# An adaLN block with a routed feed-forward: addresses from a byte view, the expert's number read earlier, 28 unread matmuls

## What was changed

1. `neurons` and `features` slice a view of W1 and W2 in bytes (`W1_8`, `W2_8`) and take the slice as float16 again. The register part becomes one product, and each address one addition.
2. The expert number of tile c + 1 is read by `read_expert` right behind `turn_slots(c + 1)`, in front of `down(c - 1)`, and no longer at the head of `gate_up(c + 1)`.
3. `keep_busy` issues matmuls whose results nobody reads: twelve of 512 columns from a buffer of ones ahead of `mod_columns`, seven and five around the last norm behind the router's table, four behind the first `turn_slots`. GpSimd writes the ones first of all.
4. ScalarE asks for the modulation weights before the condition.

```diff
+        W1_8, W2_8 = W1[:].bitcast(U8), W2[:].bitcast(U8)
+        ones16 = xn2[1][:, 0:D].bitcast(F16)
...
+            def keep_busy(n, weights, of):
+                for _ in range(n):
+                    pe.matmul(bank[3][:], weights, of, start=True, stop=True)
+
+            pe.wait_ge(s["ones_ok"], 1)
+            keep_busy(12, ones16[:, 0:P], ones16)
             pe.wait_ge(s["cond_ok"], 1)
             pe.wait_ge(wmod_in[0], 16)
...
+            pe.wait_ge(s["hi_ok"], 1)
+            pe.wait_ge(s["row_lo_ok"], B)
+            keep_busy(7, ident16[:], W1_16[:, 0:4 * P])
             norm(3, W2_OF)
+            keep_busy(5, ident16[:], W1_16[:, 0:4 * P])
...
             def neurons(e, part, kc, of):
-                return W1_16[:, bass.ds(e * 2 * W1_EXP + part * W1_EXP + kc * W1_ROW + of, P)]
+                at = part * W1_EXP + kc * W1_ROW + of
+                return W1_8[:, bass.ds(e * (2 * W1_EXP * HALF_BYTES) + at * HALF_BYTES, P * HALF_BYTES)].bitcast(F16)
 
             def features(e, part, fc):
-                return W2_16[:, bass.ds(e * 2 * W2_EXP + part * W2_EXP + fc * D, D)]
+                at = part * W2_EXP + fc * D
+                return W2_8[:, bass.ds(e * (2 * W2_EXP * HALF_BYTES) + at * HALF_BYTES, D * HALF_BYTES)].bitcast(F16)
...
+            def read_expert(c):
+                expert[c] = pe.value_load(tile_ei[0:1, c:c + 1], min_val=0, max_val=E - 1)
+
             def gate_up(c):
 
-                e = expert[c] = pe.value_load(tile_ei[0:1, c:c + 1], min_val=0, max_val=E - 1)
+                e = expert[c]
...
             turn_slots(0)
+            keep_busy(4, ident16[:], W1_16[:, 0:4 * P])
             pe.wait_ge(s["tile_ok"], 1)
+            read_expert(0)
...
                 gate_up(c)
                 if not last(c):
                     turn_slots(c + 1)
+                    read_expert(c + 1)
...
+            sc.dma_start(wmod_sb[:, 0:DC * 2 * D], wmod[:, 0:DC * 2 * D]).then_inc(wmod_in[0], 16)
             sc.dma_start(cond_raw[:], cond).then_inc(s["cond_in"], 16)
-            sc.dma_start(wmod_sb[:, 0:DC * 2 * D], wmod[:, 0:DC * 2 * D]).then_inc(wmod_in[0], 16)
...
+            po.memset(ones16, 1.0).then_inc(s["ones_ok"], 1)
             po.memset(half_neg[:], -0.5).then_inc(s["half_ok"], 1)
```

More of the change, by code:

```diff
@@ L14 @@
 F16 = mybir.dt.float16
+U8 = mybir.dt.uint8
+HALF_BYTES = 2
 BF16 = mybir.dt.bfloat16
@@ L330, in layer @@
         names = """const_in small_in cond_in rotf_in rott_in win_in wout_in bkv_in modgate_out ga_in scale_out scale_in scales_ok gates_out
-            half_ok veps_ok veps2_ok ident_ok cond_ok modA_done modA_ok modrow_done raw_ok modgate_ok plus_ok modB_done modB_ok modrow_ok dchain
+            half_ok veps_ok veps2_ok ident_ok ones_ok cond_ok modA_done modA_ok modrow_done raw_ok modgate_ok plus_ok modB_done modB_ok modrow_ok dchain
             halves_ok stat_ok rstd_ok xn_ok t_done hT_ok hTout_ok kv_done q_done kvsb_ok
@@ L738, in gate_up @@
                             mm = pe.matmul(bank[2 + n][:, col:col + P],
-                                           neurons(e, part, kc, of), half[:, kc * P:(kc + 1) * P], start=(k == 0), stop=(k == len(terms) - 1))
+                                           neurons(e, part, kc, of), half[:, kc * P:(kc + 1) * P],
+                                           start=(k == 0), stop=(k == len(terms) - 1))
                     mm.then_inc(s["gu_done"], 1)
```

## What the kernel has to compute

```python
mod = (_silu(L0_c) @ L0_wmod).reshape(L0_c.shape[0], 6, 1, -1)
h = _layernorm(x) * (1 + ca) + sa
x = x + ga * attn(h)            # sum over tokens of feature_map(K) * V, times Q, times W_out
h = _layernorm(x) * (1 + cb) + sb
logits = xt @ router_w.T        # top 2 of 8 experts, their weights normed to sum 1
for e in range(E):
    gate = jax.nn.silu(xt @ Wg[e].T)
    up = xt @ Wu[e].T
    out = out + gate * up @ Wd[e].T * comb[:, e:e + 1]
x = x + gb * out
```

## The kernel as it stood

| | us |
|---|---|
| median of 3 runs | 299.12 (298.08 to 299.69) |
| the profiled execution | 298.38 |
| its span | 296.4 |
| busy: TensorE, VectorE, ScalarE, GpSimd | 213.2, 180.9, 160.6, 114.6 |

### Profiler output for the unedited kernel

The page is one execution under the profiler, slowest core; times in us unless marked ns, Lnnn a source line. Parts: engine busy times, 40 slices in busy tenths (PEclk is TensorE's granted clock), DMA queues, the critical chain, the costliest instruction groups (busy, mean ns, idle before and its releaser), DMA issues.

```text
span 296.4 us, 6888 instructions
## 1 busy us (share of the span) xinstructions
PE 213.2 (72%) x2352; PEld 184.3 (62%) x2352; DVE 180.9 (61%) x464; ACT 160.6 (54%) x281; POOL 114.6 (39%) x149
## 2 busy tenths in 40 slices
PE   1889989897611767767769777777777777777760
PEld 1526867796511766656757666676677777766650
DVE  2268499979899478755845675697444434344340
ACT  2225998987646356775745777773333333333120
POOL 1038756760008020724552172455433444442222
PEclk9999989799555779999998999999999999999796
DMA  7995157285314543745461452322322222231111
GB/s 273 334 416 219 56 191 229 54 278 189 107 35 141 197 145 123 252 97 154 125 189 33 121 159 55 56 53 41 71 55 55 53 56 55 55 55 18 20 15 20
DMA packets 15203, 35.97 MB, mean 121 GB/s; under 512 B 1920, under 2 KB 9472, under 8 KB 15172
## 3 DMA queue, kind: packets, MB, share of 16 engines
q1 hardware_dynamic: 8416, 24.00, 23.6%
q0 software_dynamic: 5152, 9.05, 15.5%
q10 hardware_dynamic: 1604, 2.51, 2.3%
HBM read 30.42 MB, written 6.17 MB: 123 GB/s over the span
## 4 chain that ended last, share of the span: by engine, by line
PE 45%; issue 23%; DMA 9%; ACT 9%; DVE 8%; POOL 2%; POOLq 1%; ACTq 0%; DVEq 0%
PE bank L738 23%; PE bank L765 11%; DMA out<-shared,dest_i 4%; PE bank L547 4%; ACT W L808 3%; DMA x<-token_rows,source_i 3%; PE bank L536 2%; ACT W L815 2%; DMA W<-in_wmod 2%; PE bank L710 1%; ACT W L821 1%; PE bank L493 1%; PE bank L502 1%; DVE W L1258 1%; POOL rows L1430 1%
## 5 line engine op out<-in xcount | busy, mean ns | idle before, releaser
L738 PE MATMUL bank<-x,W 128*128 128x128 f16 x1518 | 93.1, 224 | 45.0 <-issue 45.0
L738 PEld LDWEIGHTS bank<-x,W 128*128 x1518 | 89.8, 101 | 50.6 <-issue 50.6
L1466 POOL DMA_INDIRECT out<-shared,dest_i x23 | 36.5, 1586 | 107.0 <-DVE shared L1333 103.1
L949 ACT ACTIVATE x<-bank,unscale 128x256 f32<-128x256 f32 x69 | 32.5, 473 | 83.0 <-PE bank L738 81.5
L1312 DVE SCALAR_TENSOR_TENSOR shared<-bank,unscale,x 128x256 f32<-128x256 f32 (+1 forms) x92 | 37.9, 417 | 62.4 <-ACT x L949 61.1
L1019 DVE SCALAR_TENSOR_TENSOR W<-staged,w_scale_bits,W 128x1408 f16<-128x1408 f32 (+1 forms) x24 | 42.0, 1750 | 1.2 <-ACT W L815 0.7
L815 ACT ACTIVATE W<-staged,w_scale_bits 128x1408 f16<-128x1408 f32 (+1 forms) x24 | 36.0, 1498 | 4.5 <-DVE w_scale_bits L1000 3.1
L808 ACT ACTIVATE W<-staged 128x1408 bf16<-128x1408 f32 (+1 forms) x24 | 33.7, 1404 | 0.0
L765 PE MATMUL bank<-W,shared 128*128 x204 | 24.2, 272 | 0.5 <-issue 0.5
L765 PE MATMUL bank<-W,xn 128*128 x187 | 23.5, 282 | 0.5 <-issue 0.5
L1430 POOL DMA_INDIRECT rows<-token_rows,source_i x12 | 14.2, 1184 | 20.4 <-DVE source_i L1264 17.0
(11 more groups left out here) (173 smaller groups left out, 294.4 us busy)
## 6 DMA issues: line engine op xcount, KB each, us to landing
staged<-in_w SPq DMA_DIRECT2D x16, 704.0 KB, 5.7
staged<-in_w SPq DMA_DIRECT2D x8, 768.0 KB, 4.3
x<-in_x SPq DMA_DIRECT2D x4, 256.0 KB, 9.2
W<-in_wmod SPq DMA_DIRECT2D x2, 512.0 KB, 8.8
token_rows<-mod_rows ACTq DMA_DIRECT2D x1, 1024.0 KB
out<-x SPq DMA_DIRECT2D x4, 256.0 KB, 4.4
token_rows<-rows SPq DMA_DIRECT2D x4, 256.0 KB, 2.2
W<-in_w_in ACTq DMA_DIRECT2D x1, 896.0 KB, 7.3
```

Of the source, the lines that this page charges most:

```text
L738: mm = pe.matmul(bank[2 + n][:, col:col + P], neurons(e, part, kc, of), half[:, kc * P:(kc + 1) * P], start=(k == 0), stop=(k == len(terms ...
L949: sc.activation(sig[:, n * PIECE:(n + 1) * PIECE], bank[2 + n][:, 0:PIECE], ACT.Silu, scale=unscale[c % 4][:, 0:1]).then_inc(s["sig_ok"], 1)
L1466: po.indirect_dma_start(out, bass.IndirectOffsetOnAxis(dest_i[:, j:j + 1], 0), y_sb[r], None, bounds_check=last_row, oob_is_err=True, comp ...
```

## A guess before measuring

The sequencer's address work was taken to bound the tile loop. Tile 1 at 100.1, tile 12 at 183, tile 22 at 243, end at 260.5; execution 262.5, median 0.74 above: 263 us, range 256 to 275.

## Measured

New time over old: 0.900, so faster.

The changed kernel takes **269.45 us** in the median (266.84 to 270.72), the kernel before 299.12: a ratio of 0.900, 95% interval 0.893 to 0.907. The forecast was 263, its range 256 to 275. The profiled execution of after took 266.84 us with a span of 264.7. Ratios to the kernel before compare the fast executions of both, medians are of all; the profiled executions of `e2_read` and `e8_unread_alone` are slow ones, 2% above the lowest time of their kernels, and no total is read from them.

The account below looks back on a forecast made before the run.

Parts of the forecast that it names:

- The sequencer as the bound: Tile loop: TensorE's sequencer prepares addresses for 3.9 us a tile, 1.9 open; the change gains 1.81 us a tile.
- the late period: Time per tile in tiles 12 to 22: 5.99 us instead of 7.80, bounds 5.76 and 6.50.
- The router: Behind the router: shorter address work and unread matmuls start tile 1 1.65 + 1.3 + 2.7 = 5.6 us earlier.
- T1: Start of tile 1's gate-up: at 100.1 us from the span's start instead of 106.23.
- The middle stage: Tiles 1 to 11, which also prepare weights of experts 4 to 7: 83 us instead of 92.8, bounds 66 and 93.
- T12: Start of tile 12's gate-up: at 183 us from the span's start, where it was 199.04.
- the to and fro: Tiles 1 to 11: VectorE and ScalarE hand work back and forth, 20.1 us per three tiles, 6.7 a tile.
- two late gathers: Tiles 1 to 11: one gather late through late results, one late as now in tile 6, 3 us each.
- TensorE bounding every tile: Rival, tile loop: all 21 periods are 5.99 us, total 246; chance 0.10.
- The middle stage keeping its pace: Rival, tiles 1 to 11: shorter tiles shrink the gathers' lead, misses keep 92.8 us, total 273; chance 0.17.
- The read staying open: Rival, tile loop: the 0.74 us read and some address instructions show, period 6.7, total 270; chance 0.10.
- A slower weight load through the byte view: Rival, gate-up: matmuls stand 83 us/1000 apart instead of 58 ns, 38 us more, total 301; chance 0.03.

Follow-up runs that it names:

- e2_read: Kernel before with only the read of the expert's number moved in front of down; old addresses, no unread matmuls, old load order: 297.6 us, ratio 0.992.
- e8_unread_alone: Kernel before with only the 28 unread matmuls and the new order of the loads; addresses and read as before: 301.4 us, ratio 0.997.
- e1_bytes: Changed kernel with only the byte view kept: read behind down, no unread matmuls, old load order: 268.6 us, ratio to before 0.902.
- e6_six_read_behind: Changed kernel with six buffers for gathered rows instead of four and the read behind down again: 256.63 us, ratio to before 0.859.
- e3_no_unread: Changed kernel without the unread matmuls and with the loads in their old order: 273.75 us, ratio to before 0.916.
- e7_six_no_unread: Changed kernel with six buffers for gathered rows, without the 28 unread matmuls, loads in their old order: 259.72 us, ratio to before 0.868.
- e5_six_again: Changed kernel with six buffers for gathered rows instead of four, gathers issued six tiles ahead, a repeat on another chip: 259.66 us, ratio 0.867.
- e11_low_twice: Changed kernel with six row buffers, VectorE taking each low half in tiles 2 to 10 twice: 270.88 us in one execution.
- e9_gather_first: Changed kernel, four row buffers, with the gather of tile j + 4 issued ahead of the scatter of tile j: 263.94 us, ratio to before 0.873.

## Review

### Why the forecast came out 6 us low

**The sequencer as the bound: right.** Both halves behave as the count of instructions says. What I had wrong is the worth of the second part: I priced the moved read at 0.23 us open in front of down and never asked what the byte view alone would leave. Read and eight instructions, 1.9 us, fit behind down; the lower bound of 5.76 that I gave the period is what `e1_bytes` and `e6_six_read_behind`, with the read behind down, reach in some of their late tiles. The open time in front of down is 0.13, so the late period is 5.89 and not 5.99.

The Trainium skill, "DMA: Bandwidth & Descriptors", section "Latency and other measured facts", gives a `tensor_load` a floor of about 600 ns. No record of the read here is that long: 298 ns in front of down, 404 behind it. From its start to the address work behind it, with its range check between, it is 0.6 to 0.8 us (226.9 to 227.5, 229.2 to 230.0).

**The router: right in the sum, T1 at 99.74 against 100.1, by parts that were partly wrong.** Tile 0's gate-up started at 94.76 (forecast 95.5) and took 3.86. But I credited the unread matmuls with the clock of tile 1 too, 1.6 us. With the short address work, which no longer leaves 3.18 us of idle time, tile 1 is at full clock without them as well (3.84 us in `e3_no_unread` and `e7_six_no_unread`).

**The middle stage: the term that was mis-sized.** Of the 83 us that I had from T1 to T12, 74 were the to and fro at 6.7 a tile, 3 the extra work of tiles 10 and 11, and 6 two late gathers: one as in the kernel before, and one made late by the extra work. The first two terms are right: 20.1 us for three tiles forecast, 20.34 measured once the gathers are out of the way, and 76.8 to 77.1 us for the whole stretch. The late gathers are mis-sized. Three came late, with waits of 4.23, 2.77 and 2.51 us, and behind the first two the clock fell; taking them away saves 8.7 to 9.0 us, not 6. The step that failed is my reading of *one* miss in the chain. The gathers of tiles 4 and 10 took as long to issue in the kernel before, 2.32 and 2.40 us; tiles of 8 us covered that. I wrote that shorter tiles shrink the lead, as a rival, and then counted the misses of the long tiles in the sum.

That the three cost no more than that shows against `e5_six_again`: the long periods are 15.1 us longer than the same tiles there, but the tiles behind them, up to T12, are 6.4 shorter (6.74, 6.83, 6.46, 5.89, 6.01 and 7.48 against 6.96, 7.34, 6.95, 7.33, 6.96 and 10.22). I take it that VectorE and ScalarE catch up while TensorE waits for rows; no run tests this by itself. Some went past T12: tiles 12 and 13 took 7.14 and 7.57 us, where I had 5.99, 2.7 us more than forecast; TensorE waits there 1.20 us for a low half of VectorE and 0.75 for the rows of tile 14. The late period, 0.1 shorter, gave 0.7 of that back. In all the profiled execution is 4.3 us above the sum; the other 2.1 are the median, which lies 2.6 us above that execution and not 0.7 as before.

**The rivals.** TensorE bounding every tile (246) is out: without late gathers the tiles still take 6.78 us, and `e11_low_twice` lengthens them. The middle stage keeping its pace (273) had the right mechanism and too large a size: 85.8 us, not 92.8. The read staying open (270) came nearest in time and is wrong. A slower weight load through the byte view is wrong: gate-up takes 3.85 us as before.

### What to carry to other kernels

Before counting on shorter tiles, list every transfer with its lead, not those that are late now: lead minus gain should say which will be late (no run here tried that). Two changes that attack one idle gap should be priced one without the other; here one of them held all of it. And unread work that is to keep a clock up has to be tried together with the change that closes the gap behind it: in tile 0 it helped only there.

### What the runs showed of the hardware that was not expected

**GpSimd was held while VectorE took a low half.** The slow gathers above are one case: that of tile 4 starts at 114.57, in the middle of a low half on VectorE (113.69 to 115.36, reading two operands from SBUF), and takes 2.36 instead of 1.07 us. In both kernels every gather of the loop that starts within a low half takes 2.3 to 2.5 us. In the kernel before these three end 0.95 us behind the low half; in the changed one 1.55, and there VectorE goes on without a pause to three subtractions that also read two operands from SBUF. `e9_gather_first` is the experiment: the gather, issued ahead of the low half, takes 1.03, and the scatter that now meets it 3.52. The up to 4 us lost ahead of the table are the other. On GpSimd the first step of the last key norm, and VectorE's low half of the same moment, in `e1_bytes` and then in `e3_no_unread`:

```profile
61.06 0.21 POOL L1411 TENSOR_SCALAR ksq<-ksq 128x2 f32<-128x2 f32 x1
...
61.59 1.68 DVE L1035 SCALAR_TENSOR_TENSOR W<-staged,w_scale_bits,W 128x1408 f16<-128x1408 f32 x1
```

```profile
62.06 1.58 POOL L1413 TENSOR_SCALAR ksq<-ksq 128x2 f32<-128x2 f32 x1
...
61.68 1.89 DVE L1037 SCALAR_TENSOR_TENSOR W<-staged,w_scale_bits,W 128x1408 f16<-128x1408 f32 x1
...
64.53 1.76 PE L564 MATMUL bank<-kinv,shared 128*128 128x1 f32 x8 [2.73 <-issue]
```

The program is the same up to there. In the second, GpSimd came 1.0 us later, behind the low half instead of in front of it; two columns took 1.58 us instead of 0.21, TensorE stood idle for 2.73 us in front of the attention sum, the clock fell to half from 64.6 to 71.5, and the table ended at 92.1 instead of 88.0. The thirteen profiled executions divide by it: where both steps of that norm began before the low half (six, before and after among them), the table ended at 87.7 to 88.8; where one of them began behind it and took 1.4 us longer (seven), at 89.2 to 92.1. This sorts runs that were made for other reasons; none moved the step on purpose. The Trainium skill, "SBUF — State Buffer", section "Who interferes with whom", says that a VectorE instruction with two inputs from SBUF contends with a GpSimd instruction that reads SBUF, that the ports they share are an exclusive lock, and that issue order decides who is blocked. The rows agree: the step that began behind the low half, 62.06 to 63.64, ends with it (63.57).

So a shift of about 1 us in an attention stage that nobody touched goes with a table that ends up to 4 us later. The moved read, the order of the loads and the unread matmuls together are worth less, some 2 us by the stages above.
